# The first MLP product of a fused two-layer cross-attention kernel, from one f32 product to three float32r passes, with the step orders reworked

## The diff under test

The weights of the first MLP product still arrive as f32 in the two value buffers. They are now split as well: piece `f c` (128 x 1024) goes to high and low parts in the two query buffers, high parts on ScalarE, low parts on GpSimd (`f 0`) and VectorE (`f 1`). The last norm is split into `hT` high and low like the other two, and `fc1` makes three float32r passes of 128 columns each where it made one f32 matmul. The order lists of all five engines are changed in many places; shown are the head of the DMA list and the tails around the MLP.

```diff
 ORDER = {
     "tensor": """
...
-        values 15, outputs 13, outputs 14, norm_out 2 0, outputs 15, fc1 0 0, fc1 0 1, norm_out 2 1, fc2 0 0 0,
-        fc2 0 0 1, fc1 1 0, fc1 1 1, fc2 0 1 0, fc2 0 1 1, fc2 1 0 0, fc2 1 0 1, fc2 1 1 0, fc2 1 1 1""",
+        values 15, outputs 14, norm_out 2 0, outputs 15, fc1 0 0, fc1 0 1, norm_out 2 1, fc2 0 0 0, fc2 0 0 1,
+        fc1 1 0, fc1 1 1, fc2 0 1 0, fc2 0 1 1, fc2 1 0 0, fc2 1 0 1, fc2 1 1 0, fc2 1 1 1""",
     "scalar": """
...
-        transposes 14, ctx_hi 13, transposes 15, ctx_hi 14, ctx_hi 15, split_hi v 8, gelu_table, gelu 0 0 0,
-        gelu 0 0 1, gelu 0 1 0, split_hi v 9, gelu 0 1 1, gelu 1 0 0, gelu 1 0 1, gelu 1 1 0, gelu 1 1 1""",
+        exps 14, transposes 12, transposes 13, ctx_hi 11, exps 15, ctx_hi 12, gelu_table, transposes 14, ctx_hi 13,
+        transposes 15, ctx_hi 14, ctx_hi 15, split_hi f 0, split_hi f 1, split_hi v 8, gelu 0 0 0, gelu 0 0 1,
+        split_hi v 9, gelu 0 1 0, gelu 0 1 1, gelu 1 0 0, gelu 1 0 1, gelu 1 1 0, gelu 1 1 1""",
     "vector": """
...
-        ctx_lo 13, values 14, add 1 0, stats 2 0, ctx_lo 14, values 15, xn 2 0, ctx_lo 15, norm_out 2 0, add 1 1,
+        values 14, add 1 0, stats 2 0, ctx_lo 14, values 15, xn 2 0, ctx_lo 15, norm_out 2 0, split_lo f 1, add 1 1,
         stats 2 1, xn 2 1, gelu 0 0 0, gelu 0 0 1, norm_out 2 1, gelu 0 1 0, gelu 0 1 1, gelu 1 0 0, gelu 1 0 1,
         gelu 1 1 0, gelu 1 1 1, y 0, y 1""",
     "gpsimd": """
...
+        residual_bias 1 1, split_lo o 5, split_lo o 6, norm 12, norm 13, norm 14, split_lo o 7, norm 15, rstd 2 0,
+        split_lo f 0, residual_bias 2 0, rstd 2 1, split_lo v 8, split_lo v 9, residual_bias 2 1""",
     "sync": """
-        ctx, l0w, load first 0, x, load first 1, load k 1, prm, load k 2, load q 0, load row 1, load v 1, load v 0,
...
+        ctx, l0w, x, load first 0, load first 1, load k 1, load k 2, load q 0, load v 0, prm, bo, load q 1,
...
@@ -257,10 +257,14 @@
                 return [half_of(t[:, 0, :], n) for t in W["k"]]
+            if kind == "f":
+                return [t[:, n, :] for t in W["q"]]
             return [t[:, n % SLOTS[kind], :] for t in W[kind]]
 
         def raw_part(kind, n):
 
+            if kind == "f":
+                return w_fc1[:, n, :], in_loaded["fc1"], 16
             src, loaded, count = raw_slot((kind, n))
@@ -539,9 +543,10 @@
-                        pe.wait_ge(ln_scaled, B * LAYERS + b + 1)
+                        pe.wait_ge(hT_ready, B * LAYERS + b + 1)
                         if i == 0 and b == 0:
-                            pe.wait_ge(in_loaded["fc1"], 16)
+                            for c in range(C):
+                                pe.wait_ge(*lo_count(("f", c)))
                             for kind in evac:
                                 pe.wait_ge(evac[kind], 2 * SETS)
@@ -550,8 +555,9 @@
                         for j in range(FC // 2):
                             f = i * (FC // 2) + j
                             for c in range(C):
-                                mm = pe.matmul(fc1_ps[:, j * P:(j + 1) * P], w_fc1[:, c, f * P:(f + 1) * P], ln_t[:, b, c, :],
-                                               start=c == 0, stop=c == C - 1)
+                                w = [t[:, f * P:(f + 1) * P] for t in part("f", c)]
+                                m = [t[:, c, b * P:(b + 1) * P] for t in hT]
+                                mm = passes(pe, fc1_ps[:, j * P:(j + 1) * P], w, m, c == 0, c == C - 1)
                         mm.then_inc(fc1_done, 1)
@@ -578,7 +584,9 @@
-                        if m >= 0 and kind == "o":
+                        if kind == "f":
+                            act.wait_ge(done["q"], 2 * SETS)
+                        elif m >= 0 and kind == "o":
                             act.wait_ge(out_done, last_unit(m) + 1)
@@ -730,8 +738,6 @@
                         last.then_inc(ln_scaled, 1)
-                        if norm == LAYERS:
-                            continue
                         if norm:
                             dve.wait_ge(done["q"], 2 * NHG * norm)
```

More of the change, by code:

```diff
@@ L73 @@
     "tensor": """
[L74 to L83, removed]
@@ L84 @@
-        transposes 13, values 12, v 15, transposes 14, values 13, outputs 11, values 14, transposes 15, outputs 12,
-        values 15, outputs 13, outputs 14, norm_out 2 0, outputs 15, fc1 0 0, fc1 0 1, norm_out 2 1, fc2 0 0 0,
-        fc2 0 0 1, fc1 1 0, fc1 1 1, fc2 0 1 0, fc2 0 1 1, fc2 1 0 0, fc2 1 0 1, fc2 1 1 0, fc2 1 1 1""",
-    "scalar": """
[L88 to L98, removed]
-        transposes 14, ctx_hi 13, transposes 15, ctx_hi 14, ctx_hi 15, split_hi v 8, gelu_table, gelu 0 0 0,
-        gelu 0 0 1, gelu 0 1 0, split_hi v 9, gelu 0 1 1, gelu 1 0 0, gelu 1 0 1, gelu 1 1 0, gelu 1 1 1""",
@@ L101 @@
-    "vector": """
[L102 to L113, removed]
-        ctx_lo 13, values 14, add 1 0, stats 2 0, ctx_lo 14, values 15, xn 2 0, ctx_lo 15, norm_out 2 0, add 1 1,
@@ new lines @@
+        context, l0_keys, l0_queries 0, l0_values, l0_queries 1, l0_scores 0, l0_scores 1, k 0, k 1, l0_transposes 0,
+        l0_transposes 1, l0_out 0, l0_out 1, k 2, k 3, norm_out 0 0, norm_out 0 1, k 4, k 5, q 0, q 1, q 2, scores 0,
+        q 3, v 0, scores 1, v 1, v 2, scores 2, transposes 0, q 4, values 0, q 5, scores 3, transposes 1, v 3, k 6,
+        transposes 2, scores 4, values 1, q 6, transposes 3, k 7, values 2, q 7, v 4, scores 5, transposes 4,
+        outputs 0, v 5, scores 6, outputs 1, values 3, v 6, v 7, values 4, transposes 5, scores 7, outputs 2,
@@ new lines @@
+        transposes 6, outputs 3, values 5, k 8, transposes 7, values 6, outputs 4, v 8, outputs 5, values 7, v 9,
+        outputs 6, outputs 7, k 9, k 10, norm_out 1 0, k 11, norm_out 1 1, k 12, k 13, q 8, q 9, q 10, scores 8,
+        k 14, q 11, scores 9, q 12, q 13, scores 10, transposes 8, v 10, values 8, k 15, transposes 9, q 14,
+        scores 11, transposes 10, q 15, values 9, v 11, values 10, v 12, scores 12, outputs 8, transposes 11,
+        scores 13, v 13, transposes 12, scores 14, outputs 9, v 14, values 11, outputs 10, scores 15, values 12,
@@ new lines @@
+        transposes 13, v 15, values 13, transposes 14, outputs 11, outputs 12, values 14, transposes 15, outputs 13,
+        values 15, outputs 14, norm_out 2 0, outputs 15, fc1 0 0, fc1 0 1, norm_out 2 1, fc2 0 0 0, fc2 0 0 1,
+        fc1 1 0, fc1 1 1, fc2 0 1 0, fc2 0 1 1, fc2 1 0 0, fc2 1 0 1, fc2 1 1 0, fc2 1 1 1""",
+    "scalar": """
+        context, split_hi first 0, l0_keys, split_hi first 1, l0_queries 0, l0_queries 1, l0_values, split_hi k 1,
+        l0_exps 0, l0_exps 1, split_hi k 2, l0_transposes 0, split_hi q 0, l0_transposes 1, k 0, k 1, split_hi v 0,
+        split_hi q 1, k 2, k 3, k 4, k 5, split_hi v 1, split_hi q 2, exps 0, exps 1, split_hi k 3, transposes 0,
+        split_hi v 2, exps 2, ctx_hi 0, transposes 1, exps 3, split_hi q 3, k 6, split_hi o 0, transposes 2, exps 4,
+        split_hi v 3, ctx_hi 1, split_hi o 1, k 7, transposes 3, split_hi q 4, split_hi k 4, exps 5, ctx_hi 2,
+        split_hi v 4, split_hi o 2, transposes 4, exps 6, ctx_hi 3, split_hi o 3, transposes 5, exps 7, ctx_hi 4,
+        transposes 6, ctx_hi 5, split_hi q 5, transposes 7, split_hi k 5, split_hi k 6, ctx_hi 6, k 8, ctx_hi 7,
+        split_hi v 5, k 9, k 10, split_hi k 7, k 11, k 12, k 13, split_hi v 6, split_hi o 4, split_hi q 6, exps 8,
+        k 14, exps 9, split_hi q 7, transposes 8, exps 10, transposes 9, k 15, exps 11, transposes 10, split_hi o 6,
+        ctx_hi 8, split_hi o 5, split_hi v 7, ctx_hi 9, exps 12, transposes 11, exps 13, ctx_hi 10, split_hi o 7,
+        exps 14, transposes 12, transposes 13, ctx_hi 11, exps 15, ctx_hi 12, gelu_table, transposes 14, ctx_hi 13,
+        transposes 15, ctx_hi 14, ctx_hi 15, split_hi f 0, split_hi f 1, split_hi v 8, gelu 0 0 0, gelu 0 0 1,
+        split_hi v 9, gelu 0 1 0, gelu 0 1 1, gelu 1 0 0, gelu 1 0 1, gelu 1 1 0, gelu 1 1 1""",
@@ new lines @@
+    "vector": """
+        split_lo first 0, l0_keys, context, l0_queries 0, l0_queries 1, l0_max 0, l0_max 1, l0_norm 0, l0_norm 1,
+        split_lo k 2, split_lo k 1, l0_out 0, stats 0 0, l0_out 1, stats 0 1, xn 0 0, xn 0 1, norm_out 0 0,
+        norm_out 0 1, split_lo q 1, q 0, q 1, q 2, max 0, split_lo v 1, recip 0, q 3, max 1, v 0, split_lo q 2,
+        recip 1, v 1, split_lo k 3, max 2, v 2, q 4, values 0, recip 2, max 3, q 5, split_lo v 2, v 3, recip 3,
+        split_lo q 3, max 4, values 1, split_lo o 0, q 6, recip 4, ctx_lo 0, ctx_lo 1, q 7, max 5, split_lo o 1, v 4,
+        values 2, recip 5, split_lo k 4, v 5, max 6, values 3, recip 6, ctx_lo 2, split_lo v 4, ctx_lo 3,
+        split_lo q 4, v 6, max 7, values 4, recip 7, v 7, values 5, ctx_lo 4, ctx_lo 5, split_lo o 3, values 6,
+        ctx_lo 6, add 0 0, values 7, ctx_lo 7, stats 1 0, v 8, add 0 1, v 9, xn 1 0, stats 1 1, xn 1 1, norm_out 1 0,
```

(22 more changed lines are left out.)

## What the kernel has to compute

```python
# x, ctx: (16, 128, 256) f32. Layer 0: a small cross-attention over channels
q = einsum('bcn,dc->bnd', x, Wq) + bq;  k, v likewise from ctx
x = einsum('bcm,bnm->bcn', v, softmax(q k)) + x
# then two layers of cross-attention on ctx, H = 16 heads of K = 128, D = 256
for layer in (1, 2):
    h = layer_norm(x, ln_scale, ln_offset)
    qh = h @ wq + bq;  kh = ctx @ wk + bk;  vh = ctx @ wv + bv   # one bias key and value appended
    weights = softmax(qh kh / sqrt(K))
    x = x + (weights vh) @ wo + bo
# and an MLP, F = 1024
h = layer_norm(x, ln_mlp_scale, ln_mlp_offset)
out = x + gelu(h @ w_fc1 + b_fc1, approximate=False) @ w_fc2 + b_fc2
```

## The kernel as it stood

| what | value |
|---|---|
| time, median of three runs | 172.92 us |
| span of the profiled execution (slowest core) | 168.3 us |
| spans of the eight cores | 163.5 to 168.3 us |
| TensorE matmul busy | 154.2 us (92%) |
| VectorE busy | 116.9 us (69%) |
| ScalarE busy | 99.9 us (59%) |
| GpSimd busy | 82.4 us (49%) |
| share of TensorE in the chain that ended last | 77% |
| first MLP product in that chain (L553) | 4% |

### One profiled run, no edit

The page is one execution under the profiler, slowest core; times in us unless marked ns, Lnnn a source line. Parts: engine busy times, 40 slices in busy tenths (PEclk is TensorE's granted clock), DMA queues, the critical chain, the costliest instruction groups (busy, mean ns, idle before and its releaser), DMA issues.

```text
span 168.3 us, 3252 instructions; the slowest of 8 cores (163.5 to 168.3 us)
## 1 busy us (share of the span) xinstructions
PE 154.2 (92%) x1154; PEld 145.9 (87%) x1154; DVE 116.9 (69%) x225; ACT 99.9 (59%) x262; POOL 82.4 (49%) x69
## 2 busy tenths in 40 slices
PE   0679895799999799999999999999999999999993
PEld 0259695898999699989999999999989999999993
DVE  0066989658787589986865875866489574785891
ACT  3168865055737897496851368565784748354540
POOL 1020379002289056848398606859673565037420
PEclk9999999789999999999999999999999999999999
DMA  3698882301999964708506606054810000820001
GB/s 100 151 338 258 274 217 90 125 2 38 149 286 310 407 238 170 232 18 282 220 0 243 260 13 239 4 182 194 305 73 0 0 0 6 277 96 4 0 0 62
DMA packets 7871, 24.67 MB, mean 147 GB/s; under 512 B 816, under 2 KB 2352, under 8 KB 7728
## 3 DMA queue, kind: packets, MB, share of 16 engines
q1 hardware_dynamic: 7856, 24.48, 44.9%
HBM read 24.21 MB, written 0.26 MB: 145 GB/s over the span
## 4 chain that ended last, share of the span: by engine, by line
PE 77%; DMA 11%; DVE 5%; issue 2%; ACT 1%; SPq 1%
PE bank L272 52%; PE bank L524 7%; DMA raw<-w_all 7%; PE bank L500 7%; PE bank L553 4%; DMA x<-x_in 4%; PE bank L511 3%; DVE hT_hi L738 2%; DVE wq_lo L284 1%; PE bank L442 1%; PE bank L447 1%; DVE ln_t L730 1%; ACT wq_hi L585 1%; PE bank L482 1%; PE bank L475 1%
## 5 line engine op out<-in xcount | busy, mean ns | idle before, releaser
L383 POOL TENSOR_TENSOR prob<-prob,rinv 128x512 f32<-128x512 f32 x16 | 19.4, 1213 | 28.8 <-DVE rinv L774 28.8
L636 ACT ACTIVATE prob<-bank,nmax 128x129 f32<-128x129 f32 x64 | 22.7, 370 | 7.9 <-DVE nmax L767 7.9
L272 PE MATMUL bank<-hT_hi,wq_hi 128*128 128x256 f32 x64 | 19.6, 305 | 3.8 <-DVE hT_lo L740 2.7
L760 DVE TENSOR_SCALAR qT<-bank,params 128x256 f32<-128x256 f32 x32 | 13.9, 477 | 10.1 <-PE bank L272 10.1
L624 ACT ACTIVATE kT<-bank,params 128x256 f32<-128x256 f32 x32 | 13.2, 476 | 11.7 <-PE bank L272 11.7
L272 PE MATMUL bank<-ctxT_hi,wk_hi 128*128 128x256 f32 x64 | 19.1, 298 | 0.0
L272 PE MATMUL bank<-wo_hi,cTs_hi 128*128 128x256 f32 x64 | 18.8, 294 | 0.1
L272 PE MATMUL bank<-hT_hi,wq_lo 128*128 128x256 f32 x64 | 18.8, 293 | 0.0
L272 PE MATMUL bank<-hT_lo,wq_hi 128*128 128x256 f32 x64 | 18.8, 293 | 0.0
L272 PE MATMUL bank<-ctxT_lo,wk_hi 128*128 128x256 f32 x64 | 18.2, 285 | 0.0
L272 PE MATMUL bank<-ctxT_hi,wk_lo 128*128 128x256 f32 x64 | 18.2, 285 | 0.0
(11 more groups left out here) (99 smaller groups left out, 448.4 us busy)
## 6 DMA issues: line engine op xcount, KB each, us to landing
raw<-w_all SPq DMA_DIRECT2D x33, 512.0 KB, 6.4
raw<-rows_all SPq DMA_DIRECT2D x8, 512.0 KB, 6.3
v<-fc_in SPq DMA_DIRECT2D x1, 1024.0 KB, 5.6
raw<-w_all SPq DMA_DIRECT2D x2, 256.0 KB, 7.5
bo_rows<-bo_all SPq DMA_DIRECT2D x1, 384.0 KB, 11.3
cin<-ctx_in SPq DMA_DIRECT2D x1, 256.0 KB, 3.5
x<-x_in SPq DMA_DIRECT2D x1, 256.0 KB, 7.1
out<-x SPq DMA_DIRECT2D x2, 128.0 KB, 1.7
```

The lines of the kernel that those rows point to most:

```text
L272: mm = pe.matmul(out_ap, w[a], m[b], start=first and n == 0, stop=last and n == 2)
L383: pool.tensor_tensor(prob[:, u % 2, :, 0:P], prob[:, u % 2, :, 0:P], rinv[:, u % 2, :].unsqueeze(2).to_broadcast([P, HG, P]), ALU.mult).th ...
L636: last = act.activation(prob[:, u % 2, h, :], score_ps[half][:, j * TS:(j + 1) * TS], ACT.Exp, bias=nmax[:, u % 2, half, j:j + 1], accum_o ...
L760: last = dve.tensor_scalar(QT[:, n % QUERIES, h, :], bank_of(("q", j))[:, i * R:(i + 1) * R], prm[:, at_col:at_col + 1], SCALE, ALU.add, A ...
```

## Timing with the edit

The edit cost 13.7% of the run time.

The kernel went from 173.04 us (median of four runs, 172.45 to 175.04) to 197.91 us (195.7 to 200.49): a ratio of 1.137, 95% interval 1.122 to 1.151, which is 23.7 us of the time before. The ratio compares only executions in the faster of two states that the chip shows, and two of the changed kernel's four were in the slower one. The forecast was 175.7 us.

The account below looks back on a forecast made before the run. TensorE, busy for 92% of the span, was taken to bound the kernel: 172.9 + 3.6 (longer first MLP product) + 1.2 (splits) - 2.0 (orders) = 175.7 us, range 170.4 to 179.5 us.

Parts of the forecast that it names:

- The cost of a narrow float32r matmul: First MLP product: 48 matmuls per batch entry at about 0.11 us, set by weight loads; 1.8 us more per entry, 3.6 in all.
- The splits ahead of the product: Activation copy, difference and VectorE's low weight part before the first MLP product: 1.2 us together; second entry delayed up to 0.8 us.
- a gain of 2.0 us: Reworked orders win back most of the 2.4 us wait for x and trim smaller waits: 2.0 us less.
- The lower one: Weight loads keep up with 128 columns: first MLP product 3.1 us per entry, splits hide, kernel about 170.5 us; no separate chance.
- The upper one: Float32r this narrow runs no faster than an f32 matmul, 0.22 us each, adding some 14 us; called rarer, above the range.

## Looking back

### Why the prediction was wrong

The forecast was 175.7 us, and the kernel took 197.9 us. The main cause of the 23.7 us is not the arithmetic of the new product but what stands around it: waits of TensorE for VectorE, many of whose instructions ran long beside a subtraction of GpSimd, and the half-speed clock of TensorE after such waits. With the new product alone, in the old orders, the kernel took 186.5 us; its tail, from the third norm on, grew by 13.2 us, of which only 3.6 us are the longer arithmetic. With the new orders alone it took 190.6 us, and 179.6 us once GpSimd's later subtractions were cut to an eighth.

- **The cost of a narrow float32r matmul was right.** The forecast took 0.11 us for each, set by its weight load, and 1.8 us more for each of the two products. At the full clock the trace has 0.111 us, and a kernel with 64 in place of 128 columns kept 0.111 us, where a cost by columns would have halved it. At the granted clock of 1.2 GHz the same matmuls came every 0.213 us. The Trainium skill, "TensorE: Matmul & The Clock Gate", section "LDWEIGHTS (loading the stationary operand)", gives a load as its columns divided by 1.2, in ns, which is 107 ns for 128; this case's traces agree at the full clock (111 ns), and at 1.2 GHz the measured 213 ns decides. No run here varied the load alone, so that it is the load, and not another fixed cost of a matmul, is the likely reading and not shown.

- **The clock was left out of the sum, and it cost 6.2 us in the tail.** The step that failed is that waits and late splits were priced at their own length only. On the slowest core the first product ran entirely at 1.2 GHz: 10.3 us from its first matmul to the next work, where 5.4 us are what it takes at 2.4 GHz. The transposes and the 12 matmuls of the second MLP product behind it took 3.0 us and not 1.7 us. TensorE had been idle for 3.2 us just before. With that stretch filled by 28 spare transposes the first product took 5.4 us on all eight cores, so the idle stretch is what cost it its clock. The Trainium skill, "TensorE: Matmul & The Clock Gate", section "HAM oscillation — how this bites in real kernels", says that idle gaps send TensorE back to half rate and that the work after them starts cold; the trace agrees, with a granted clock of 0.50 after the 3.2 us. The kernel's time did not fall with the stretch filled (199.0 us): a wait of 1.5 us for the second batch entry then stood open, on four cores the clock fell later, in the second product, and the time is that of the slowest core.

- **The splits ahead of the product were sized at 1.2 us, and TensorE stood idle for 3.2 us.** The forecast let the last output product hide the first batch entry's splits. But that product ended at 164.95 us, while the high copy of the activations ran until 165.96 us, and the low difference and VectorE's low part of the weights (1.21 us) came behind it. The copy was taken as 0.61 us and took 2.09 us, as it began 0.4 us after GpSimd had begun a subtraction of 2.38 us; it took 0.29 us for the second batch entry. The difference took 0.83 us, and 0.42 us for the second entry. At the short durations the idle stretch would have been about 1.0 us, an estimate (3.2 - 1.8 - 0.4 us) that no run tested. For the second entry, where a delay was forecast, none showed, as the slow first product hid it. So the term was put on the wrong entry and was too small. On the slowest core 3.2 us of idle, 0.5 us for a low part of the last attention output, 3.6 us of arithmetic and 6.2 us of clock make 13.5 us of the 13.6 us that its tail grew. Before the change a copy of the same size already took 2.03 us beside a GpSimd subtraction of 2.35 us, so this price could have been read.

- **The orders were given a gain of 2.0 us and lost some 11 us ahead of the tail** (5.0 and 5.6 us). The wait for x did shrink, from 2.4 to 0.9 us on the slowest core. But a wait of 2.9 us for the next operand of the small cross-attention at the start (`l_qk`) took its place, and the first attention projection started at 13.2 us where it had been 12.9 us (medians of the cores). Between the second norm and the third TensorE had no idle time before (55.3 us busy in 55.3 us); after, it had 2.4 to 6.3 us, and the stretch took 60.9 us. With GpSimd's subtractions cut to 128 of 1024 columns, not one step moved and the f32 product in place, that stretch took 56.2 us and not 60.9 us, and the tail 18.6 us and not 25.5 us. This shows that the length of the subtractions, and not the sequence as such, makes that loss. Cutting them also makes their results come sooner, but TensorE had waited directly for such a result for 0.4 us at most. What points to the hold-up is that VectorE, with no instruction changed, was busy for 37.6 us and not 42.9 us in that stretch on core 7, and that its copy and its scaling in the tail took 0.3 and 0.5 us where each had taken 2.4 us. The Trainium skill, "SBUF — State Buffer", section "Who interferes with whom", says that VectorE and GpSimd share a port pair as an exclusive lock, and that for an instruction which uses it the later one blocks until the first ends; the traces agree, with VectorE's 2.44 us beside GpSimd's 2.35 us.

- **What stays open** is the first stage, up to the second norm, where the changed kernel lost 5 us (93.1 to 98.1 us, medians of the cores). Beside the wait for `l_qk` TensorE waits there for 2.3 us for a scaling of VectorE that again ran beside a GpSimd subtraction, and for splits and copies; the granted clock was 0.77 from 24.5 to 32 us and 0.75 from 90 us on, on core 7. With the old order of the loads under the new lists the kernel took 206.5 us, because engines then waited for pieces not yet loaded (GpSimd for 20.4 us on one core). So the order of the loads is neither shown nor ruled out as a part of the loss.

- **The two rivals of the forecast.** The lower one, that the loads keep up with 128 columns, did not happen, as 0.111 us a matmul shows. Its own sum is also off: 172.9 - 1.0 - 2.0 us is 169.9 us, not 170.5 us, and lies below the forecast's range. The upper one, called rarer, a float32r matmul of 0.22 us and 14 us more, describes the first product's spacing but for another reason: that pace is the clock's, and the same matmul came every 0.111 us some 13 us later.

### What to carry to other kernels

Before changing the operand type of a small product, count its weight loads, as 48 narrow matmuls at 0.111 us (5.4 us) cost more than 16 f32 ones of two records each (3.6 us). Price the copies and splits ahead of it by a row in which GpSimd is busy too, here 2.0 to 2.4 us for a copy, and not by the shortest row, 0.3 us.

A wait of 3.2 us ahead of the product cost 6.2 us of clock as well, so a new dependence on the critical path is to be priced with both. A new order of steps can lose more by making VectorE and GpSimd overlap than it gains in waits: here 11 us came back without moving a step. And a wait that ends sooner is worth only what the next one leaves of it.

### What the runs showed of the hardware that was not expected

- The clock fell without an idle stretch: with 64 columns a matmul, back to back every 0.111 us, it went to 1.2 GHz at 175.5 us on core 2. With half the columns the tail took 32.7 to 37.3 us, and with all of them 30.7 to 31.3 us.
- Equal work doesn't bring the clock down on every core: in the kernel with the idle stretch filled all eight cores had the same 1.5 us of idle TensorE, and 2.1 to 2.9 us after it ended the clock fell on four and held on four (tails of 31.7 to 32.9 us against 27.0 to 28.6 us). That this wait lowered it is not shown.
- Matmuls of 64, 128 and 256 columns in float32r came at the same 0.213 us at the low clock; at the high one they took 0.111, 0.111 and 0.120 us.
